# Layer 1 of a four-layer network: the feed-forward part of one group beside the experts of the group before, mixing inside a later attention

### Which function is being tuned?

```python
def _L1_attn_ref(x, ...):             # 16 query heads, 4 key/value heads of 64, rope
    q, k, v = ...                     # low-rank updates are folded into the weights beforehand
    attn = softmax(einsum('bhqd,bhkd->bhqk', q, k) * ATTN_SCALE)
    return _lora_proj(merge(attn @ v), Wo, oA, oB)

def _L1_ffn_ref(x, ...):
    xn = (x - mu) * rsqrt(var + EPS) * ln_gamma + ln_beta
    abel_out = _gelu(xn @ abel_w + abel_b)
    topw, topi = top_k(xn @ moe_gate_w + moe_gate_b, 2)       # of 8 experts
    w_dense = sum(one_hot(topi) * softmax(topw)[..., None], axis=-2)
    h = _gelu(einsum('bsd,edh->ebsh', xn, ew1) + eb1)         # every expert on every token, 128 -> 256
    eo = einsum('ebsh,ehd->ebsd', h, ew2) + eb2
    moe_out = einsum('ebsd,bse->bsd', eo, w_dense)
    for i in range(3):
        moe_out = moe_out @ expm(gens[i])                     # one product, rot, made once
    gate = sigmoid(concatenate([abel_out, moe_out]) @ gc_w + gc_b)
    return x + abel_out * (1 - gate) + moe_out * gate

x = _layernorm(x + _L0_ffn_ref(x, ...))      # its last sum and norm stand at the head of a layer-1 group
x = _layernorm(x + _L1_attn_ref(x, ...))
x = _layernorm(x + _L1_ffn_ref(x, ...))
```

### Which lines change?

The iteration of layer 1 becomes two blocks: an attention, and a stage `l1_stage(g)`. The stage runs the experts of group g-1, and beside them, put into the experts' steps, the two norms, the router and the plain branch (`abel`) of group g and the gathering, addition and norm of group g+1. The two norms of group g are made from one set of statistics. The mixing and last norm of group g-2 are put into the steps 7 to 19 of the attention of group g, by `mix_side`; part of the mixing moves to GpSimd there. The results of two groups are alive at once, so there are second buffers and copies between them (`x_now`, `x_next` and so on). The loop covers five groups; a prologue and an epilogue of straight code hold the other iterations. `l1_route`, `l1_experts` and `pre_norm`'s use in layer 1 go. Lines not shown hold semaphores, views and the unchanged loop of the experts.

```diff
-    ring = (4, 5, 6, 7) if side is None else (4, 5, 7)
+    ring = (4, 5, 6, 7) if side is None or side.step6 is None else (4, 5, 7)
...
-                elif side is not None:
-                    side.bank_free(pe)
-                elif items:
+                elif items and last_in[6] is not None:
                     taken_by(pe, last_in[6])
+                if side is not None:
+                    side.before_values(pe, i)
...
+                if t == 0 and side is not None:
+                    side.before_out(pe)
...
+                    if i == side.step7 and items:
+                        taken_by(pe, last_in[7])
                     side.tensor(pe, i)
...
-def l1_attention(group):
+def l1_attention(side=None):
...
+              k_by=lambda c: where_is["k", c // 4], v_by=lambda i: [where_is["v", i // NCH]], side=side)
...
-def l1_route():
...
+def as_tokens(ap):
+    return ap.rearrange("p (t d) -> p t d", t=NT)
+x_now, x_next = as_tokens(xT2[:, :]), as_tokens(bigC[:, 0, 512:1024])
+gelu_now, gelu_next = other[:, :, :], as_tokens(bigC[:, 1, 512:1024])
+xnT_now, xnT_next = bigC[:, 2, 512:1024], bigB[:, 7, :]
+weights_next = v3(tiny[:, 18, :], NT)
+
+def l1_stage(group, experts=True, norm=True, combine=True, x_to=None, gelu_to=None, xnT_to=None, weights_to=None):
...
+            def side(e):
+                if norm and e == 2:
+                    pe.wait_ge(normed, 2 * NT)
+                    for t in range(NT):
+                        last = nc.tensor.transpose(bank[7][:, t * P:(t + 1) * P], y[:, t, :], ident)
+                    last.then_inc(turned, 1)
+                if norm and e == 4:
+                    pe.wait_ge(xn_done, 1)
+                    if experts:
+                        pe.wait_ge(step_s, 1)
+                    for t in range(NT):
+                        last = nc.tensor.matmul(bank[6][:, t * NE:(t + 1) * NE], xnT_new[:, t * P:(t + 1) * P], W("l1f", "gate_w"),
+                                                start=True, stop=True)
+                    last.then_inc(made, 1)
+                    for t in range(NT):
+                        last = nc.tensor.matmul(bank[7][:, t * P:(t + 1) * P], xnT_new[:, t * P:(t + 1) * P], W("l1f", "abel_w"),
+                                                start=True, stop=True)
+                    last.then_inc(abel_made, 1)
+                if norm and e == 7:
+                    pe.wait_ge(weighed, 1)
+                    for t in range(NT):
+                        last = nc.tensor.transpose(bank[6][0:8, t * P:(t + 1) * P], weights_new[:, t, :], ident)
+                    last.then_inc(wt, 1)
+                if combine and e == 8:
+                    pe.wait_ge(biased, 1)
+                    pe.wait_ge(x_done, NT)
+                    for t in range(NT):
+                        last = nc.tensor.transpose(bank[7][:, t * P:(t + 1) * P], x_tok[:, t, :], ident)
+                    last.then_inc(xt, 1)
...
+                side(e)
...
+                if norm and n == 6:
+                    act.wait_ge(turned, 1)
+                    act.activation(xnT_new, bank[7][:, :], ACT.Identity, bias=W("l1f", "beta"), scale=W("l1f", "gamma"))\
+                       .then_inc(xn_done, 1)
+                if norm and n == 12:
+                    act.wait_ge(shifted, 1)
+                    act.activation(e_t, d_t, ACT.Exp).then_inc(exped, 1)
+                if norm and n == 15:
+                    act.wait_ge(biased, 1)
+                    act.activation(gelu_to, abel, ACT.Gelu)
+                if experts:
+                    act.wait_ge(up, n + 1)
+                    if n >= 4:
+                        act.wait_ge(down, (n - 4) // 2 + 1)
+                    act.activation(hb[n % 4], bank[n % 4][:, :], ACT.Gelu, bias=W("l1f", "eb1")[:, n:n + 1]).then_inc(act_done, 1)
+            if norm and xnT_to is None:
+                act.wait_ge(up, 2 * NE)
+                act.wait_ge(xn_done, 1)
+                act.activation(xnT_now, xnT_new, ACT.Copy)
+            if norm:
+                act.wait_ge(wt, 1)
+                act.activation(weightsT[:, :], bank[6][0:8, :], ACT.Copy)
+            if combine:
+                act.wait_ge(xt, 1)
+                act.activation(xT[:, :], bank[7][:, :], ACT.Copy)
...
+            def side(e):
+                if norm and e == 0:
+                    chain = Chain(dve, rs)
+                    statistics(r_tok, 0, stat, mean)
+                    dve.tensor_scalar(var_e[:, 0:NT], mv[:, 0:NT, 1], LN_EPS, None, ALU.add).then_inc(rs, 1)
+                    chain.n += 1
+                    chain(dve.tensor_scalar(var_e[:, NT:2 * NT], mv[:, 0:NT, 1], 1.0 + LN_EPS, LN_EPS * LN_EPS, ALU.mult, ALU.add))
+                    rsqrt(dve, chain, var_e[:, 0:2 * NT], rstd[:, 0:2 * NT], newton[:, 0:2 * NT])
+                if norm and e == 1:
+                    for k, dst in ((NT, y), (0, x_to)):
+                        for t in range(NT):
+                            dve.tensor_scalar(dst[:, t, :], r_tok[:, t, :], mv[:, t, 0:1], rstd[:, k + t:k + t + 1],
+                                              ALU.subtract, ALU.mult).then_inc(normed, 1)
+                if combine and e == 2:
+                    nxt = group + 1
+                    chain = kept["c0"] = Chain(dve, rs0)
+                    dve.wait_ge(fetched, 16 * NT * (nxt + 1))
+                    dve.tensor_tensor(res, fetching[:, :, :], gate0[:, bass.ts(nxt, NT)].unsqueeze(2).broadcast_to([P, NT, P]),
+                                      ALU.mult).then_inc(scaled, 1)
+                    dve.tensor_copy(slot_now[:, :], slot_r[:, bass.ts(nxt + 1, NT)]).then_inc(ready, 1)
+                    dve.wait_ge(scaled, 1)
+                    chain(dve.tensor_tensor(r2, res, x_all[:, bass.ts(nxt, NT), :], ALU.add))
+                if combine and e == 3:
+                    chain = kept["c0"]
+                    statistics(r2, 8, stat0, mean0)
+                    chain(dve.tensor_scalar(var_e[:, 8:8 + NT], mv[:, 8:8 + NT, 1], LN_EPS, None, ALU.add))
+                    rsqrt(dve, chain, var_e[:, 8:8 + NT], rstd[:, 8:8 + NT], newton[:, 8:8 + NT])
+                if norm and e == 5:
+                    chain = kept["r"] = Chain(dve, route_s)
+                    dve.wait_ge(made, 1)
+                    chain(dve.tensor_tensor(lg, v3(bank[6][:, 0:NT * NE], NT), W("l1f", "gate_b").unsqueeze(1).broadcast_to([P, NT, NE]), ALU.add))
+                    kept["top"] = top2(dve, chain, lg, NE)
+                    mxs = kept["top"][0]
+                    dve.tensor_tensor(d_t, mxs[:, :, 1], mxs[:, :, 0], ALU.subtract).then_inc(shifted, 1)
+                if norm and e == 6:
+                    dve.wait_ge(abel_made, 1)
+                    dve.tensor_tensor(abel, v3(bank[7][:, :], NT), W("l1f", "abel_b").unsqueeze(1).broadcast_to([P, NT, P]), ALU.add)\
+                       .then_inc(biased, 1)
+                    chain = kept["r"]
+                    mxs, h1, h2 = kept["top"]
+                    dve.wait_ge(exped, 1)
...
+                    dve.sem_inc(weighed, 1)
+                if combine and e == 7:
+                    for t in range(NT):
+                        dve.tensor_scalar(x_tok[:, t, :], r2[:, t, :], mv[:, 8 + t, 0:1], rstd[:, 8 + t:9 + t],
+                                          ALU.subtract, ALU.mult).then_inc(x_done, 1)
             for e in range(NE):
+                side(e)
+                if not experts:
+                    continue
...
+            if norm and weights_to is None:
+                dve.tensor_copy(weights_of, weights_new)
+        @block.gpsimd
+        def _(pool):
+            if combine:
+                pool.wait_ge(scaled, 1)
+                pool.wait_ge(ready, 1)
+                fetch(pool)
...
+def mix_side(group):
...
+    def tensor(pe, i):
+        if i == 7:
+            for t in range(NT):
+                last = nc.tensor.transpose(bank[7][:, t * P:(t + 1) * P], acc[:, t, :], ident)
+            last.then_inc(turned, 1)
+        if i == 9:
+            pe.wait_ge(copied, 1)
+            for t in range(NT):
+                last = nc.tensor.matmul(bank[7][:, t * P:(t + 1) * P], accT[:, t * P:(t + 1) * P], rot[:, :], start=True, stop=True)
+            last.then_inc(made, 1)
+    def scalar(act, i):
+        if i == 8:
+            act.wait_ge(turned, 1)
+            act.activation(accT, bank[7][:, :], ACT.Copy).then_inc(copied, 1)
+        if i == 13:
+            act.wait_ge(summed, 1)
+            act.activation(g_, z1, ACT.Exp, scale=-1.0).then_inc(exped, 1)
+    def gpsimd(pool, i):
+        if i == 7:
+            pool.tensor_tensor(p1, gelu_now, gc[:, 0:P].unsqueeze(1).broadcast_to([P, NT, P]), ALU.mult).then_inc(first, 1)
+        if i == 8:
+            pool.tensor_tensor(r, x_now, gelu_now, ALU.add).then_inc(again, 1)
+        if i == 9:
+            pool.wait_ge(again, 1)
+            pool.tensor_tensor(r, r, x_now, ALU.add).then_inc(ready, 1)
+        if i == 14:
```

(197 more changed lines are left out.)

### What did one profiled run look like?

How to read it: one execution, slowest core, us unless ns; L and a number is a source line. 1 busy time by engine, 2 the same in 40 slices (tenths; PEclk the granted TensorE clock), 3 DMA queues, 4 the chain that set the end, 5 groups by cost and what they waited for, 6 DMA issues and landing times. The chain is left out here.

```text
span 4604.9 us, 67749 instructions
## 1 busy us (share of the span) xinstructions
PE 3232.7 (70%) x22126; PEld 2053.7 (45%) x22126; DVE 2710.9 (59%) x8508; ACT 1861.3 (40%) x5201; POOL 1000.3 (22%) x1235
## 2 busy tenths in 40 slices
PE   5888886676677676676567667767875676667666
PEld 3544544444444454454344334344444454445444
DVE  4756655064565456455456565556566677666766
ACT  1545543132333243243223333323354556455645
POOL 1434433042143134134000000000021222022203
PEclk9989998788888798798778787878887888788888
DMA  2000001200000000000000000000000000000000
GB/s 88 4 3 3 5 3 57 85 3 3 1 3 4 3 1 4 3 0 4 35 1 0 0 0 0 0 0 0 0 1 3 3 0 3 3 3 0 3 3 2
DMA packets 21342, 38.89 MB, mean 8 GB/s; under 512 B 2172, under 2 KB 16541, under 8 KB 19928
## 3 DMA queue, kind: packets, MB, share of 16 engines
q1 hardware_dynamic: 18792, 31.82, 2.0%
q0 software_dynamic: 2304, 4.37, 0.4%
HBM read 27.86 MB, written 8.68 MB: 8 GB/s over the span
## 5 line engine op out<-in xcount | busy, mean ns | idle before, releaser
L678 POOL TENSOR_TENSOR prob<-prob,rsum 128x512 f32<-128x512 f32 x512 | 521.5, 1039 | 837.6 <-DVE rsum L613 837.6
L530 PE MATMUL banks<-probT,bigC 128*64 128x256 f32 (+1 forms) x3072 | 391.7, 375 | 137.6 <-ACT probT L735 80.0
L492 PE MATMUL banks<-bigB,bigA 64*128 64x256 f32 (+1 forms) x3072 | 417.5, 393 | 78.5 <-ACT prob L714 32.4
L600 DVE TENSOR_REDUCE nmax<-banks 128x4 f32<-128x1024 f32 x256 | 313.5, 1225 | 129.9 <-PE banks L492 129.6
L492 PEld LDWEIGHTS banks<-bigB,bigA 64*128 64x128 f32 x3072 | 258.5, 196 | 204.0 <-issue 66.3
L530 PEld LDWEIGHTS banks<-probT,bigC 128*64 128x64 f32 x3072 | 195.4, 137 | 322.8 <-ACT probT L735 202.2
L714 ACT ACTIVATE prob<-banks,nmax,tiny 128x256 f32<-128x256 f32 x512 | 284.3, 567 | 75.3 <-DVE nmax L607 69.8
L714 ACT ACTIVATE prob<-banks,nmax 128x256 f32<-128x256 f32 x512 | 238.3, 478 | 130.1 <-DVE nmax L600 130.1
L735 ACT ACTIVATE probT<-banks 128x512 f32<-128x512 f32 (+1 forms) x384 | 214.3, 558 | 159.3 <-PE banks L509 159.0
L624 DVE COPY probT<-banks 128x512 f32<-128x512 f32 (+1 forms) x384 | 246.9, 643 | 41.1 <-PE banks L509 37.0
L509 PEld LDWEIGHTS banks<-w_const,prob 64*128 64x128 f32 x5632 | 210.4, 141 | 117.8 <-issue 79.5
(11 more groups left out here) (409 smaller groups left out, 6942.2 us busy)
## 6 DMA issues: line engine op xcount, KB each, us to landing
home_l<-in_l1f SPq DMA_DIRECT2D x1, 2321.5 KB, 13.0
bigA<-in_l0f SPq DMA_DIRECT2D x4, 578.0 KB, 3.9
bigB<-in_l0f SPq DMA_DIRECT2D x4, 578.0 KB, 6.1
home_l<-in_l2f SPq DMA_DIRECT2D x1, 2312.0 KB, 9.9
home_l0a<-in_l3a SPq DMA_DIRECT2D x1, 2120.0 KB, 8.9
home_l0a<-in_l0a SPq DMA_DIRECT2D x1, 2048.0 KB, 10.7
slots<-prob SPq DMA_DIRECT2D x2, 1024.0 KB, 7.5
bigC<-rpe_rows SPq DMA_DIRECT2D x1, 2048.0 KB, 8.0
```

The costliest lines, as they stand in the source:

```text
L492: mm = nc.tensor.matmul(bank[2 * (i % 2) + e][:, qc * S:qc * S + keys[qc]], bigA[half(e), c, b * S + qc * P:b * S + qc * P + P], keys_of(c ...
L530: mm = nc.tensor.matmul(bank[6][half(e), q0:S], bigC[:, b * SC + kc, v_col(2 * c + e):v_col(2 * c + e) + HD], probT[:, i % 2, e, kc * S:kc ...
L600: reduced = dve.tensor_reduce(nmax[:, i, :, :], banks[:, 2 * (i % 2):2 * (i % 2) + 2, :] .rearrange("p e (q t) -> p e q t", q=SC), op=ALU. ...
L678: pool.tensor_tensor(v, v, rsum[:, i, e, :].unsqueeze(2).broadcast_to([P, SC, S]), ALU.mult)\
```

### How long did it take before?

| what | value |
|---|---|
| time, median of 3 | 4613.14 us (4604.25 to 4613.63) |
| the profiled execution: its own time, and the span of its profile | 4606.74 us, 4604.9 us |
| PE (TensorE matmul) busy | 3232.7 us, 70% of the span |
| DVE (VectorE) busy | 2710.9 us, 59% |
| ACT (ScalarE) busy | 1861.3 us, 40% |
| POOL (GpSimd) busy | 1000.3 us, 22% |
| mean granted clock of TensorE | 0.842 of full speed |

### What was predicted before the run?

Layer 1's attention second half and experts were taken as TensorE-bound, the rest as small VectorE chains. Hiding these gains 133 us in seven stages and 24 us in six mixings: 4613 - 157 = 4456 us, range 4415 to 4500 us.

### Did it help?

The changed kernel takes 4370.78 us (median of 4 runs, 4367.12 to 4382.26) against 4610.37 us of the kernel before beside it (4604.25 to 4613.63).

What follows compares the result with a forecast made beforehand.

Steps and rivals of the forecast that it cites:

- What leaves the path: Layer 1's chains outside the attention's second half and experts: 20.2 + 8.8 us for seven groups, 12.0 us for six.
- bound by TensorE: Layer 1: PE busy 42.13 of 48.3 us in the attention's second half, 31.68 of 33.0 us among the experts.
- 20.2 + 8.8 us: Per group of layer 1: 20.2 us of norms, routing and branch, 8.8 us of combining and norm, leaving the path.
- 12.0 us for six: Mixing, last norm and loop restart: 18.4 us less the 6.4 us idle start that stays, leaving the path in six groups.
- 10 us that come back: In each experts' stage, moved work and waits return 10 of 29.0 us; the stage gains 19 us, seven times: 133 us.
- 4 us of moved TensorE work: Experts' stage: TensorE still does the moved work, 6.81 + 1.24 us busy at clock 0.55, about 4 us at full speed.
- 6 us of waits: Experts' stage: waiting on the router's softmax in the in-order ScalarE stream, and copies at the stage's end, 6 us more.
- the sum: Whole kernel: 133 us from the stages and 24 us from the mixing, 4613 - 157 = 4456 us.
- 8 us per mixing inside an attention: Attention: VectorE gets 9.6 us and TensorE 1.79 us more; VectorE's free 18 us is not always where needed, cost 8 us.
- the 24 us of the sum: Mixing moved into the attention gains 4 us, six times: 24 us.
- the 19 us of the three restarts less: Layer 1's loop has three restarts fewer, 19 us, which the boundaries of the straight code were let use up.
- strongest way to the other side: In-order queues return all 41.0 us as waits, ten boundaries cost 6.4 us each: 4658 us; slower given 0.03.

### Why the prediction forecast the direction and only two thirds of the size

The main cause of the 240 us: the VectorE chains of layer 1 (norms, routing, combining, mixing) no longer stand alone between the attentions. With these chains put back into the open, in the changed kernel's order, the kernel took 4510.2 us against 4370.8, so hiding them beside TensorE's work is worth 139 us. Another 96 us stay when nothing is hidden (4510.2 against the 4606.1 us of the kernel before beside it). By the traces these are chains that are shorter, experts that open at full clock, and three loop restarts less; of the three only the clock was tried alone, by filling TensorE's idle time in the kernel before, and gave 15 to 26 us. The forecast put its whole gain down to hiding. What leaves the path came out as it was summed, since a hidden chain does not count by its length; the misses are in what it let come back.

- The forecast took the attention and the experts for bound by TensorE, and the rest for VectorE chains with TensorE almost empty: right. The stretch between two attentions fell from 82.5 to 43.4 us while TensorE's and VectorE's busy time over the whole kernel changed by about 1%.
- It let 20.2 + 8.8 us leave the path for seven groups and 12.0 us for six: right in size. Outside the experts the stretch between two attentions went from 48.9 us (82.5 less 33.6) to 7.6 us (43.4 less 35.8), 41 us less, as forecast.
- It charged each stage, the block in which the experts of one group run beside the chains of the next, with 10 us that come back, 4 us of moved TensorE work and 6 us of waits: this step failed. From the bias products to the last accumulation the experts took 33.3 us before, on average, and 36.7 us in the seven such stages, so 3.4 us come back; in four of the loop's five stages 35.8 us, about 2 us more than before. In such a stage of the loop the moved work delays the experts by 3.1 us (0.76, 1.79 and 0.55 us at the three steps where it stands in front of an expert), and the wait for the softmax by 2.1 us. The copies at the end run under the last expert's work; the last of them ends 0.4 us behind its last accumulation.

  And 3.1 us are earned back there, 2.3 us on average of the seven stages, for which the forecast had no term. Before, TensorE's granted clock was 0.55 in the 20 us of norms and routing, the lower of its two levels (1.2 and 2.4 GHz) for most of it, and the experts opened at that level, 7.9 us for their first products; now the attention runs into the experts, and in five of the seven stages the same products take 4.8 us. Filling TensorE's idle time in the kernel before with products that nobody reads gave the same 4.8 us in five of eight groups and took 0.6% off the time (4582.7 against 4609.0 us). The rule of the Trainium skill, page "TensorE: Matmul & The Clock Gate", section "What's actually happening", is that half rate is the default and activity releases it; both traces agree, 5.90 against 3.70 us for the same eight products. The lower charge is some 46 of the 76 us by which layer 1 beat the sum (233 us measured, 157 summed).
- It charged 8 us per mixing inside an attention: the mechanism was right, the size too high. The six attentions with the mixing took 33 us more than without, 5.5 us each, where 48 us were charged; that is another 15 of the 76 us. With the mixing put alone ahead of the attention the kernel took 4422.1 us, so hiding it is worth 51 us, twice the 24 us of the sum: it costs 5.5 us in the attention and not 8, and in the open, with its copies, 14.6 us and not 12.0.
- It let the boundaries of the straight code use up the 19 us of the three restarts less: charged too high. The last 15 of the 76 us lie here and in the one chain of norms, routing and combining that still stands in the open, between the first two attentions. That stretch is 21.1 us long; the same work took about 30 us before (36.7 us less a restart of 6.3), which leaves, as an estimate, 6 us of the 19 that the boundaries did not use up. A restart costs more than straight code: the stretch between attentions is 43.4 us with a restart in it and 40.5 us where the loop is left.
- Its strongest way to the other side was that the in-order queues return everything as waits: it did not happen. Of the eight experts in a stage one waits longer than 1 us.

What shortened the chain in the open is read and not separated by a run: with the stage cut into experts and rest, chain and restart take 25.6 us where the kernel before took 36.7. In that rest one set of statistics serves two norms, the combining of the next group fills VectorE while TensorE and ScalarE work on this one, and the blocks' ends are fewer. How the 11 us divide among the three was not tried.

### What carries over to other kernels?

When a chain of small VectorE steps moves beside a stretch that TensorE bounds, charge the TensorE work that moves with it and the one wait that stands in an in-order stream, and credit the clock: what follows the chain no longer opens at the lower level. Look in the trace for how long the first products behind an idle stretch take against the same products later; here that was 3.1 us of a 33.6 us stage. Read it in every stage and not in one: here two of seven stages still opened 1.7 us slower than the others. Before giving all of a gain to overlap, time the new order with the overlap taken out: here four tenths of the gain stayed.

### What did the runs show of the hardware?

VectorE and GpSimd got in each other's way at one point of the attention with the mixing. Step 15 of the changed kernel, three engines in order of time:

```profile
1364.35 3.03 DVE L1778 SCALAR_TENSOR_TENSOR bigB<-bigB,tiny 128x128 f32<-128x128 f32 x4
1364.51 2.10 POOL L682 TENSOR_TENSOR prob<-prob,rsum 128x512 f32<-128x512 f32 x2
...
1368.41 1.98 PE L530 MATMUL banks<-probT,bigC 128*64 128x256 f32 x8 [3.36 <-DVE probT L628]
```

And the same four VectorE operations in the kernel before, where GpSimd rests:

```profile
1582.61 1.14 DVE L1582 SCALAR_TENSOR_TENSOR r_tok<-bigA,tiny,r_tok 128x128 f32<-128x128 f32 x4
```

The same sizes took 3.03 us beside GpSimd's two multiplications and 1.14 us without them. In each of the six mixings the first of the four starts ahead of GpSimd's multiplication and takes 0.32 us, the second and third take 1.13 and 1.12 us, each ending 0.15 us behind one multiplication, and the fourth 0.69 us beside a GpSimd copy; the mean of the 24 is 817 ns, against 348 ns in the kernel before and 346 ns where the mixing was put alone ahead of the attention. The copy behind them came late, and TensorE idled 3.36 us in each of the six, where it idled 0.34 us a step before. In the lines above its next eight products ran at a granted clock of 0.50, 1.98 us against 1.08 us for the same eight a step before. As an estimate, about 1.9 us (3.03 less 1.14) of the 5.5 us per mixing are this; a run without GpSimd's part was not made. The Trainium skill, page "SBUF — State Buffer", section "SBUF: two separate sides", says that a VectorE operation with two inputs in SBUF and a GpSimd operation that reads SBUF lock each other out for a whole instruction; these rows agree, as VectorE's four alone (1.14 us) and GpSimd's two (2.10 us) add up to about the 3.03 us that the four took here.
